# Attention step in another order: probability copies inside the softmax's second half, Wwin matmuls ahead of the second key projection, head-norm factors one step later

## What was changed

Four programs are written in another order; no work is added or removed. `softmax_b` is cut in three, which VectorE takes at different places, with two semaphores of their own (`v_br`, `v_bp`) where a wait stood before. VectorE's other instructions of the step stand in a new order. `window` moves from behind `values(i4, 0)` to ahead of the second key projection on TensorE, and `window_out` with it on ScalarE; the second `stat_q` of a step now waits for that step's `window_out`. `unit_rstd`, `unit_table` and the store of `kt` move from the last step of a unit into the step after it, and the load of `rkb` for a unit's first tile with them. `unit_stats` and `unit_variance` stay where they were.

```diff
@@ -536,9 +537,6 @@
                                  in_=bass.AP(sc_dram[i4 % 3].tensor, 0,
                                              [[2056, n], [1024, 2], [1, 8 * K17]])
                                  ).then_inc(m_g[i4 % 2], 16)
-                if i4 is not None and i4 % 4 == 0:
-                    sp.wait_ge(m_kt[(i4 // 4) % 2], 16 * (i4 // 8 + 1))
-                    load_table(i4)
                 if i5 is not None:
                     n = nq(i5)
                     sp.wait_ge(m_sca, 16 * (i5 + 1))
@@ -548,6 +546,17 @@
                                  in_=bass.AP(aw_dram[i5 % 3].tensor, 0,
                                              [[2048, n], [1, 2048]])
                                  ).then_inc(m_wide[i5 % 2], 16)
+                if s and s % 4 == 0 and s <= 20:
+                    u = s // 4 - 1
+                    sp.wait_ge(g_kt, u + 1)
+                    nj = 4 if u < 4 else 3
+                    sp.dma_start(out=bass.AP(kt_dram[u].tensor, 0,
+                                             [[32, 116], [116 * 32, nj], [1, 32]]),
+                                 in_=view(kt[u % 2], 0, [[32, nj], [1, 32]], 116)
+                                 ).then_inc(m_kt[u % 2], 16)
+                if i4 is not None and i4 % 4 == 0:
+                    sp.wait_ge(m_kt[(i4 // 4) % 2], 16 * (i4 // 8 + 1))
+                    load_table(i4)
                 mt = turn_of(s)
                 if mt is not None:
                     sp.wait_ge(v_x1, mt + 1)
@@ -567,14 +576,6 @@
                 for place in range(5):
                     for k in fill_steps(s, place):
                         store_hidden(k)
-                if s % 4 == 3 and s < 20:
-                    u = s // 4
-                    sp.wait_ge(g_kt, u + 1)
-                    nj = 4 if u < 4 else 3
-                    sp.dma_start(out=bass.AP(kt_dram[u].tensor, 0,
-                                             [[32, 116], [116 * 32, nj], [1, 32]]),
-                                 in_=view(kt[u % 2], 0, [[32, nj], [1, 32]], 116)
-                                 ).then_inc(m_kt[u % 2], 16)
             def load_copy(e):
                 at = 4096 + 8192 * GPOS[e]
                 sp.dma_start(out=wall[:, at:at + 8192],
@@ -731,8 +732,10 @@
             def stat_q(n):
                 u, c = n // 8, n % 8
                 statbank_free(n)
-                if n >= 2:
-                    pe.wait_ge(a_wp, min((n - 2) // 2 + 1, NAT))
+                if n % 2:
+                    pe.wait_ge(a_wp, min(n // 2 + 1, NAT))
+                elif n:
+                    pe.wait_ge(a_wp, min(n // 2, NAT))
                 pe.wait_ge(v_s2q, n + 1)
                 for j, w in unit_tiles(u):
                     col = 48 * j + 6 * c
@@ -934,6 +937,9 @@
                 if pj:
                     normed(2 * s + 1)
                     stat_q(2 * s)
+                if s < NAT:
+                    window(s)
+                if pj:
                     proj("k", 2 * s + 1)
                 if s == 24:
                     ranks(0)
@@ -944,8 +950,6 @@
                     stat_q(2 * s + 1)
                 if i4 is not None:
                     values(i4, 0)
-                if s < NAT:
-                    window(s)
                 if pj:
                     stat_k(2 * s)
                 if i4 is not None:
@@ -1239,15 +1243,27 @@
                                    by_head(band[i % 2], n), AX.X))
                 v.tensor_tensor(L, L, heads(smx, 0, n), ALU.subtract).then_inc(v_L, 1)
 
-            def softmax_b(i):
+            def softmax_b1(i):
 
                 n = nq(i)
                 L = b3(band[i % 2], n)
                 v.wait_ge(a_e, i + 1)
                 chain(v.tensor_scalar(b3(bden, n), L, -1.0, 1.0, ALU.mult, ALU.add))
-                chain(v.reciprocal(b3(bden, n), b3(bden, n)))
-                chain(v.scalar_tensor_tensor(L, L, 1.0, b3(bden, n),
-                                             ALU.add, ALU.mult))
+                v.reciprocal(b3(bden, n), b3(bden, n)).then_inc(v_br, 1)
+
+            def softmax_b2(i):
+
+                n = nq(i)
+                L = b3(band[i % 2], n)
+                v.wait_ge(v_br, i + 1)
+                v.scalar_tensor_tensor(L, L, 1.0, b3(bden, n),
+                                       ALU.add, ALU.mult).then_inc(v_bp, 1)
+
+            def softmax_b3(i):
+
+                n = nq(i)
+                L = b3(band[i % 2], n)
+                v.wait_ge(v_bp, i + 1)
                 chain(v.reduce_sum(view(smx, 16, [[8, 2], [1, 8]], n),
                                    by_head(band[i % 2], n), AX.X))
                 chain(v.reciprocal(smx[0:n, 32:48], smx[0:n, 16:32]))
@@ -1473,34 +1489,38 @@
                 if pj:
                     square("q", 2 * s)
                 if i5 is not None:
-                    softmax_b(i5)
-                if pj:
-                    square("q", 2 * s + 1)
+                    softmax_b1(i5)
                 fill(s, 1)
                 if i6 is not None:
                     att_turn_out(i6, 0)
+                if i5 is not None:
+                    softmax_b2(i5)
                 if pj:
                     normed_out(2 * s)
+                fill(s, 2)
+                if i6 is not None:
+                    att_turn_out(i6, 1)
+                    att_values_out(i6, 0)
+                if pj:
+                    square("q", 2 * s + 1)
+                    normed_out(2 * s + 1)
                 if mt is not None:
                     norm_x(mt)
                 if pj:
                     square("k", 2 * s)
-                fill(s, 2)
-                if i6 is not None:
-                    att_turn_out(i6, 1)
-                if mt is not None:
+                if i5 is not None:
+                    softmax_b3(i5)
+                if mt is not None and not pj:
                     norm_x2(mt)
-                if pj:
-                    normed_out(2 * s + 1)
-                if i6 is not None:
-                    att_values_out(i6, 0)
-                if mt is not None:
-                    low_part(mt)
-                if pj:
-                    square("k", 2 * s + 1)
                 fill(s, 3)
                 if i6 is not None:
                     att_values_out(i6, 1)
+                if mt is not None and pj:
+                    norm_x2(mt)
+                if pj:
+                    square("k", 2 * s + 1)
+                if mt is not None:
+                    low_part(mt)
                 if s % 4 == 3 and pj:
                     unit_stats(s // 4)
                 if s == 23:
@@ -1751,6 +1771,10 @@
                     proj_out("q", 2 * s + 1)
                     proj_out("k", 2 * s)
                 fill(s, 2)
+                if s < NAT:
+                    window_out(s)
+                if s and s % 4 == 0 and projecting(s - 1):
+                    unit_rstd(s // 4 - 1)
                 if pj:
                     proj_out("k", 2 * s + 1)
                 if s == 24:
@@ -1759,9 +1783,6 @@
                 if i4 is not None:
                     pen_tanh(i4)
                     proj_out("v", 2 * i4)
-                if s < NAT:
-                    window_out(s)
-                if i4 is not None:
                     proj_out("v", 2 * i4 + 1)
                 if mt is not None:
                     x_turn_out(mt, 0)
@@ -1772,8 +1793,6 @@
                     x_turn_out(mt, 1)
                 if mo is not None:
                     proj_out("o", 2 * mo + 1)
-                if s % 4 == 3 and pj:
-                    unit_rstd(s // 4)
 
             pairs = [(pP[0], pP[1]), (pS[0], pS[1]), (pA, pST)]
             attention_left(a)
@@ -2005,11 +2024,12 @@
                 if mt is not None:
                     rstd_x(mt)
                     high_part(mt)
+                if s and s % 4 == 0 and projecting(s - 1):
+                    unit_table(s // 4 - 1)
                 if i4 is not None:
                     penalty_b(i4)
                 if s % 4 == 3 and projecting(s):
                     unit_variance(s // 4)
-                    unit_table(s // 4)
                 if s == 20:
                     q.wait_ge(p_P, P_USE[("k", 39)] + 1)
                     for j in range(4):
```

1 line of the change is left out of this document (added).

## The computation

```
q = ln_head(silu(x @ Wq));  k = ln_head(silu(x @ Wk));  v = silu(x @ Wv)      # 16 heads of 64
wp = silu(x @ Wwin + bwin)                                                    # 32 columns
width = sigmoid(wp[:, :16]) * 8 + 0.5;  sharp = sigmoid(wp[:, 16:]) * 9.5 + 0.5
scores[w] = q . k[position + w - 8] / 8                                       # 17 keys around a query
attn = softmax(scores - (1 - sigmoid((width - |w - 8|) * sharp)) * 10000)
x1 = layernorm(x + silu((attn @ v) @ Wout))
out = layernorm(x1 + top2_experts(x1) + shared_expert(x1))
```

## Baseline

| | us |
|---|---|
| median of 3 runs (1088.56 to 1093.01) | 1090.2 |
| the profiled execution, its time | 1089.48 |
| its span on the slowest core (core 4) | 1087.9 |
| cores of the profiled execution | 1074.6 to 1087.9 |
| granted TensorE clock, core 4, mean | 0.901 |
| TensorE matmuls busy, core 4 | 833.2 |
| VectorE, ScalarE, GpSimd busy | 482.6, 366.4, 272.5 |

### One profiled run, no edit

How to read it: one execution, slowest core, us unless ns; L and a number is a source line. 1 busy time by engine, 2 the same in 40 slices (tenths; PEclk the granted TensorE clock), 3 DMA queues, 4 the chain that set the end, 5 groups by cost and what they waited for, 6 DMA issues and landing times.

```text
span 1087.9 us, 19153 instructions; the slowest of 8 cores (1074.6 to 1087.9 us)
## 1 busy us (share of the span) xinstructions
PE 833.2 (77%) x5706; PEld 449.3 (41%) x5783; DVE 482.6 (44%) x968; ACT 366.4 (34%) x602; POOL 272.5 (25%) x403
## 2 busy tenths in 40 slices
PE   1976787888788677755897997799998975997560
PEld 0543454454445455532444443455454432343220
DVE  2212545556566565653544537223232222436564
ACT  0242334455555534443431231022222221322333
POOL 4011123222322313233111001222221100006874
PEclk9988898899999898866998999899999988999885
DMA  9997675974796487839617229788883899878996
GB/s 162 162 159 134 132 148 129 178 154 131 160 184 158 113 185 167 182 120 189 145 67 164 75 70 322 218 213 128 137 130 84 227 230 329 319 282 264 327 322 224
DMA packets 82067, 196.44 MB, mean 181 GB/s; under 512 B 13556, under 2 KB 27508, under 8 KB 81716
## 3 DMA queue, kind: packets, MB, share of 16 engines
q0 software_dynamic: 31424, 71.31, 39.0%
q1 hardware_dynamic: 50548, 123.91, 35.6%
HBM read 174.14 MB, written 87.38 MB: 240 GB/s over the span
## 4 chain that ended last, share of the span: by engine, by line
PE 48%; DMA 17%; DVE 12%; issue 9%; ACT 6%; POOL 5%; SPq 1%; DVEq 1%; ACTq 0%; POOLq 0%
PE ps L1010 14%; PE ps L686 6%; DMA xg<-xbdram,toki 5%; PE ps L675 5%; PE ps L698 5%; PE ps L870 4%; PE ps L878 4%; DMA XT<-ydram,slots 3%; DMA ydram<-yb 3%; DVE bden L1248 3%; DMA WK<-Wk 2%; ACT sw L1672 2%; DMA SU<-Su 2%; PE ps L991 1%; PE ps L828 1%
## 5 line engine op out<-in xcount | busy, mean ns | idle before, releaser
L1010 PE MATMUL ps<-wall,xgT 128*128 x605 | 141.4, 388 | 2.4 <-issue 1.3
L1010 PEld LDWEIGHTS ps<-wall,xgT 128*128 128x128 bf16 x624 | 60.7, 99 | 69.5 <-issue 7.9
L675 PE MATMUL ps<-XT,WQ 128*128 128x448 bf16 (+1 forms) x320 | 72.6, 380 | 16.3 <-DMA WK<-Wk 16.3
L1096 PE MATMUL ps<-SD,hs 128*128 128x512 bf16 x251 | 63.2, 410 | 26.4 <-DVE xs L1569 15.6
L1672 ACT COPY sw<-ps 112x512 f32<-112x512 f32 (+1 forms) x76 | 77.0, 1121 | 15.7 <-PE ps L772 8.2
L1541 DVE TENSOR_TENSOR hb<-sil,ps 128x512 bf16<-128x512 f32 x39 | 26.8, 687 | 121.0 <-ACT sil L1796 121.0
L1010 PE MATMUL ps<-wall,XT 128*128 x258 | 62.7, 395 | 20.8 <-DVE yb L1554 16.7
L870 PE MATMUL ps<-XT,SG 128*128 128x512 bf16 x245 | 64.5, 408 | 16.9 <-DMA SU<-Su 10.5
L686 PE MATMUL ps<-WV,XT 128*128 128x512 bf16 x286 | 73.1, 402 | 2.8 <-issue 1.7
L675 PE MATMUL ps<-XT,WK 128*128 128x464 bf16 (+1 forms) x320 | 75.1, 385 | 0.0
L2037 POOL DMA_INDIRECT xg<-xbdram,toki x39 | 37.4, 960 | 141.5 <-PE ps L991 115.7
(11 more groups left out here) (247 smaller groups left out, 1539.2 us busy)
## 6 DMA issues: line engine op xcount, KB each, us to landing
ydram<-yb SPq DMA_DIRECT2D x39, 512.0 KB, 3.8
scdram<-sw SPq DMA_DIRECT2D x36, 448.0 KB, 7.1
wall<-wgbdram SPq DMA_DIRECT2D x7, 2048.0 KB
xr<-x SPq DMA_DIRECT2D x16, 512.0 KB, 7.4
x1dram<-xr SPq DMA_DIRECT2D x16, 512.0 KB, 5.3
wide<-awdram SPq DMA_DIRECT2D x18, 448.0 KB, 4.9
wgbdram<-Wg POOLq DMA_DIRECT2D x7, 1024.0 KB, 14.3
wgbdram<-Wu POOLq DMA_DIRECT2D x7, 1024.0 KB, 13.8
```

The costliest lines, as they stand in the source:

```text
L675: ins = pe.matmul(pP[use % 2][:, 0:w], W[:, 1024 * c + 128 * k:1024 * c + 128 * k + 128], xt(k, col, w), start=k == 0, stop=k == 7)
L1010: ins = pe.matmul(out, lhsT, w.bitcast(BF16), start=first, stop=last)
L1096: ins = pe.matmul(b[z][:], hs[:, TOK * c + 128 * m: TOK * c + 128 * m + 128], SD[:, 1024 * c + 512 * z: 1024 * c + 512 * z + 512], start=c ...
```

## A guess before measuring

TensorE sets the pace in steps 6 to 19, with idle waits that also lower its clock. Terms -45.6 + 5.2 - 9 + 0 + 5 = -44.4 us against 1089.5 give about 1045 us; bounds 1030 to 1060, range 1021 to 1070.

## Measured

Faster: a run takes 2.7% less time than it did.

| | before | after |
|---|---|---|
| median, us | 1091.6 | 1063.5 (1059.3 to 1077.0, 4 runs) |
| ratio | | 0.9734, 95% interval 0.9697 to 0.9771 |
| profiled execution, us | 1089.5 | 1062.2 (span 1060.7, core 0) |
| steps 6 to 19, us | 347.5 | 325.4 (forecast 301.9) |

The median of before is from runs on the same chip as those of after. The change gains about 28 us; the forecast was 45. The time lies inside the range; the gain was forecast 17 us too large. Some executions ran with one die at a lower clock and took some per cent longer: they are left out of the ratios, but not of the medians.

The account below looks back on a forecast made before the run.

Parts of the forecast that it names:

- Ordinary steps: Attention steps where no unit ends: waits of 1.92, 1.15 and 0.60 us go, 24.89 us becomes 21.3.
- The slack behind `prb`: Ordinary steps: `prb` written at +12.8 instead of +8.0, yet `wide` and `softmax_a` in time with about 3 us to spare.
- The rival of late transfers at every step: Band store and `wide` land some 4 us later, steps stay at 23.5 us, total 1065 to 1072; chance 0.18.
- Unit-ending steps: Steps 8, 12, 16: the 4.49 us wait before the scores goes, 0.9 us charged; 20.7, 22.2 and 19.2 us.
- The steps behind them: Steps 9, 13, 17: late `kt` and `rkb` delay the copy to `att`, 6.4 us a time; 27.7, 27.7, 25.5 us.
- the way to `kt`: SyncE's queue in unit-ending steps: `kt` stored behind `wide`, which waits for the 4.1 us band store, at about +18.6.
- the landing of `kt`: Store of `kt` ahead of `rkb`: taken as 3 us, between nothing and 6.9, as no profile row gives it.
- the clock, priced at 2.2 us a time: Steps 9, 13, 17: a clock drop after TensorE's 4.2 us wait costs 2.2 us, part of the 6.4.
- Transfers +5, 0.35 a step: Steps 6 to 19: transfer share rises from 0.73 to 0.84, longer landings eat slack; 0 to 20 us, taken as +5.
- Steps 20 and 21: Shared expert's weights, issued behind `penalty_b`, come later because `rkb` is issued at about +18.4 instead of +13.1: +5.2 us.
- Steps 22, 23 and behind: Steps 22 and 23: copy to `att` 2.2 us sooner, shared matmuls up to 2.4 us faster; 4.5 us a step, -9.
- Steps 4 and 5: Held by the loading of weights: late `kt` store costs up to 4, sooner copies give 2; 0, between -4 and +4.

## Afterwards

### Why the prediction was right in direction and 17 us off

**Ordinary steps: right.** Forecast 21.3; measured 21.5, 21.65, 20.8 for 10, 11, 14, and 20.8 for the lighter 15 (forecast 19.8). The waits of 1.92, 1.15 and 0.60 are gone, 0.72 stays, the clock is 1.00. The run with VectorE's order alone shows the mechanism.

**The slack behind `prb`: right in after.** The most that TensorE waits for `wide` in these steps is 0.4 us, in step 17. The rival of late transfers at every step did not come; the run with the delayed cast shows what it would have cost.

**Unit-ending steps: near.** 21.9, 21.75 and 20.9 for 8, 12, 16, forecast 20.7, 22.2 and 19.2: the wait before the scores is gone as forecast (0.5 to 0.7 us), and two of the three are 1.2 and 1.7 us longer.

**The steps behind them: this step failed.** "6.4 us a time, so 27.7, 27.7 and 25.5": measured 34.5, 29.6 and 34.5, 17.7 us more in all, and 3.4 more in step 18 behind. Three terms of that sum were too small.

The first is the way to `kt`: stored at "+18.6", it was +19.9, +18.0 and +21.4. The prediction had its path through the probability store and `wide` right, but took 4.1 us for that store, which took 5.5, 4.8 and 8.9. Beside it the score store, which the prediction left out of the chain (the band load "lands at about +17.5"; in step 8 it was only issued at +19.0), landed at the same time or up to 2 us sooner.

The second is the landing of `kt`, "I take 3": 5.1, 6.2 and 5.2. Together, `rkb` was first used at +29.1, +27.4 and +30.1, where the forecast means +25.6; and VectorE's own first softmax instruction waits for `rkb` too, not only GpSimd's penalty, which adds another microsecond. TensorE got its copy at +15.4, +14.0 and +17.4 of steps 9, 13 and 17 where +11.2 was forecast.

The third is the clock, priced at 2.2 us a time. The matmuls of step 9 take 25.2 us and those of step 13 23.7, against 20.2 in an ordinary step: 5.0 and 3.5 us.

The term "Transfers +5, 0.35 a step" spread evenly what fell on the few transfers ahead of `kt`. With a step of 21 us a 17 us cast is beside nearly every one of them. The run without casts (stores landing in 3.3 and 2.5 us, steps 9 and 17 at 25) and the run with SyncE's order changed (27.9, 27.1 and 25.6, the sizes of my forecast) show both causes: slow landings, and `kt` queued behind them.

**The factors' move, as a part.** Inside the sum it was near neutral: the 4.49 us wait gone, 6.4 us paid. Measured, it costs about 20 us on top of the other two parts and 6 us by itself. The wait before the scores did fall, by 15.7 us in all. But three times +6.4 was +13, +8 and +15.

**Steps 20 and 21:** forecast +5.2, measured 60.4 us for both against 59.8. `rkb` is issued at +17.1, not +18.4, so the weights go out 3.2 us later than before, not 5.2; they land 1.3 us faster, so the first shared matmul is 1.9 us later, counted from the start of step 20; and what follows it up to step 22 is 1.4 us shorter. The term was 5 us too large. **Steps 22, 23 and behind:** forecast -9, measured -5.2 from the start of step 22 to the end. The shared matmuls did fall from 3.19 to 1.67 us a group, with waits of 2.4 instead of 7.0 us for the copy. **Steps 4 and 5:** 57.2 against 56.5, forecast 0.

So: steps 6 to 19 -22.1, steps 20 and 21 +0.5, the rest -5.2, steps 4 and 5 +0.7, what lies ahead of step 4 -1.1: -27, against a forecast of -44.4. The kernel with SyncE's order changed gives 0.9603 of before, 1047 us on the scale of the forecast's 1045; its steps 6 to 19 still take 313 us and not 302, so that nearness is in part luck.

### What to carry to other kernels

When a result passes through a store and a load on one in-order queue, write out every issue ahead of it on that queue with the transfer each of them waits for; the slowest of these sets the time as much as its own two transfers do. When a change shortens a repeated step, background transfers of fixed length cover more of it, so landings must be read again at the new step length. Moving background work to where it does no harm needs a stretch whose transfer engines have room: here it moved the loss behind the attention. And a wait removed is not yet time gained: look at the clock of the same stretch. With the Wwin matmuls ahead alone, some 13 us of waits went and 18 us of matmul time came.
